# Edge groups with a window of their own width, and the tensor pass's one-hots on ScalarE

## The diff under test

Each group gets a width of its own, `REACHES[group]`: the nodes that 512 edges are expected to span at that place, with five standard deviations and three nodes of room, even, and at most 128. One-hots, products and additions of all passes use it in place of `WIN` and of the fixed 64 of the gate pass. In the tensor pass the one-hot moves from one VectorE operation per group to ScalarE: four `Abs` of (column - relative node) and one `Relu` of (1 - that), made one group ahead. The preparation finds edges past their group's width, and the far pass takes them too.

```diff
+def reach_of(group):
+    nodes = expected_node((group + 1) * GROUP_TILES) - expected_node(group * GROUP_TILES)
+    return min(WIN, 2 * math.ceil((nodes * (1 + 5 / math.sqrt(P * GROUP_TILES)) + 3) / 2))
...
-HOT_WIN = 64
+REACHES = [reach_of(group) for group in range(GROUPS)]
+MOST_REACH = max(REACHES)
+HOT_REACH = max(REACHES[:HOT_GROUPS])
...
 # tensor pass, ScalarE
+            def one_hots(q):
+                if q >= 1:
+                    act.wait_ge(hot_made, q)
+                if q >= 2:
+                    act.wait_ge(summed, q - 1)
+                for t in range(GROUP_TILES):
+                    ins = nc.scalar.activation(apart[:, t, 0:REACHES[q]], iota[:, 0:REACHES[q]], ACT.Abs, scale=-1.0,
+                                               bias=cols(rel, q * GROUP_TILES + t, 1))
+                ins.then_inc(apart_made, 1)
+                act.wait_ge(apart_made, q + 1)
+                nc.scalar.activation(hot[:, q % 2, :, 0:REACHES[q]], apart[:, :, 0:REACHES[q]], ACT.Relu, scale=-1.0,
+                                     bias=extra["ones"]).then_inc(hot_made, 1)
             silu(0, 0)
+            one_hots(0)
...
                     ins.then_inc(ea0_made, 1)
+                    if q + 1 < GROUPS:
+                        one_hots(q + 1)
                     for t in build.turns(q, BUILD_TURNS):
 # tensor pass, TensorE
+                    pe.wait_ge(hot_made, q + 1)
                     pe.wait_ge(operands_made, q + 1)
...
-                            ins = nc.tensor.matmul(sums[:, r, a * WIN:(a + 1) * WIN], prod[:, r, t, :], hot[:, r, t, :],
+                            ins = nc.tensor.matmul(sums[:, r, a * WIN:a * WIN + REACHES[q]], prod[:, r, t, :], hot[:, r, t, 0:REACHES[q]],
 # tensor pass, VectorE
-                    into = cols(region, start, WIN)
-                    nc.vector.tensor_tensor(into, into, sums[:, r, a * WIN:(a + 1) * WIN], ALU.add).then_inc(added, 1)
+                    into = cols(region, start, REACHES[q])
+                    nc.vector.tensor_tensor(into, into, sums[:, r, a * WIN:a * WIN + REACHES[q]], ALU.add).then_inc(added, 1)
...
-                nc.vector.tensor_tensor(hot[:, r, :, :], iota[:].unsqueeze(1).broadcast_to([P, GROUP_TILES, WIN]),
-                                        cols(rel, q * GROUP_TILES, GROUP_TILES).unsqueeze(2).broadcast_to([P, GROUP_TILES, WIN]),
-                                        ALU.is_equal).then_inc(hot_made, 1)
 # gate pass: sigmoid, product, gating (slot products and additions alike)
-                    ins = nc.scalar.activation(hot_sig[:, r, t, :], at_ps[:, 0:WIN], ACT.Sigmoid, bias=rows[:, h, t, P:P + 1])
+                    ins = nc.scalar.activation(hot_sig[:, r, t, 0:reach], at_ps[:, 0:reach], ACT.Sigmoid, bias=rows[:, h, t, P:P + 1])
...
-                    nc.tensor.matmul(sums[:, r, 0:WIN], rows[:, h, t, 0:P], hot_sig[:, r, t, :],
+                    nc.tensor.matmul(sums[:, r, 0:reach], rows[:, h, t, 0:P], hot_sig[:, r, t, 0:reach],
...
-                nc.vector.tensor_tensor(hot_sig[:, r, :, :], hot[:, r, :, :], hot_sig[:, r, :, :],
+                nc.vector.tensor_tensor(hot_sig[:, r, :, 0:reach], hot[:, r, :, 0:reach], hot_sig[:, r, :, 0:reach],
...
 # mean passes (one-hots, scaling and additions alike)
-                            ins = nc.tensor.matmul(sums[:, r, a * P:(a + 1) * P], rows[:, h, t, at:at + P], hot[:, r, t, :],
+                            ins = nc.tensor.matmul(sums[:, r, a * P:a * P + reach], rows[:, h, t, at:at + P], hot[:, r, t, 0:reach],
...
 # preparation
+            nc.vector.tensor_tensor(past_reach.rearrange("p (g t) -> p g t", t=GROUP_TILES),
+                                    rel[:, 0:TILES].rearrange("p (g t) -> p g t", t=GROUP_TILES),
+                                    reach_bc[:].unsqueeze(2).broadcast_to(shape), ALU.subtract)
+            nc.vector.tensor_scalar(in_reach, rel[:, 0:TILES], WIN - 0.5, None, ALU.is_le)
...
+            nc.vector.scalar_tensor_tensor(far.beyond[:], past_reach, -0.5, in_reach, ALU.is_ge, ALU.mult)
...
-            nc.vector.tensor_scalar(far.any[:], top[:], float(WIN), None, ALU.is_ge)
+            nc.vector.tensor_scalar(far.any[:], top[:], -0.5, None, ALU.is_ge)
```

More of the change, by code:

```diff
@@ L1091, in tensor_pass @@
         rows = s.sb("rows", [P, RING, GROUP_TILES, width])
-        hot = s.sb("hot", [P, 2, GROUP_TILES, WIN])
+        hot = s.sb("hot", [P, 2, GROUP_TILES, MOST_REACH])
         sums = s.ps("sums", [P, 2, 512])
         gathered = gathers.sems
+        apart = s.sb("apart", [P, GROUP_TILES, MOST_REACH])
+        apart_made = s.sem("apart_made")
         hot_made, operands_made = s.sem("hot_made"), s.sem("operands_made")
@@ L1302, in gate_pass @@
         rel_half, hot_rel_half = s.sb("rel_half", [P, TILES - HOT_TILES], F16), extra["hot_rel"]
-        hot, hot_narrow = s.sb("hot", [P, 2, G, WIN], BF16), s.sb("hot_narrow", [P, 2, 2, G, HOT_WIN], BF16)
-        hot_sig = s.sb("hot_sig", [P, 2, G, WIN])
+        hot, hot_narrow = s.sb("hot", [P, 2, G, MOST_REACH], BF16), s.sb("hot_narrow", [P, 2, 2, G, HOT_REACH], BF16)
+        hot_sig = s.sb("hot_sig", [P, 2, G, MOST_REACH])
         reaches, rank = s.sb("reaches", [P, 2, 3, G, SLOTS + 1], BF16), s.sb("rank", [P, 3, G, SLOTS], BF16)
@@ L1314, in gate_pass @@
         dense_ps, gate_ps = s.ps("dense", [P, 1024]), s.ps("gate", [P, 1024])
-        slots_at, hot_slots_at, own_at = P, (2 * P, 2 * P + HOT_WIN), P
+        slots_at, hot_slots_at, own_at = P, (2 * P, 2 * P + HOT_REACH), P
         gathered = gathers.sems
@@ L1410, in _ @@
                 act.wait_ge(gathered[h], gathers.count(h, G * (j // RING) + tiles_of(HOT_GROUPS + j)))
+                reach = REACHES[HOT_GROUPS + j]
                 for t in range(G):
-                    ins = nc.scalar.activation(hot_sig[:, r, t, :], at_ps[:, 0:WIN], ACT.Sigmoid, bias=rows[:, h, t, P:P + 1])
+                    ins = nc.scalar.activation(hot_sig[:, r, t, 0:reach], at_ps[:, 0:reach], ACT.Sigmoid, bias=rows[:, h, t, P:P + 1])
                 ins.then_inc(sig_made, 1)
@@ L1422, in at_dst @@
                     pe.wait_ge(own_stored, owns_before(j))
-                nc.tensor.matmul(at_ps[:, 0:WIN], extra["w_dst"], cols(x, base, WIN),
+                reach = REACHES[HOT_GROUPS + j]
+                nc.tensor.matmul(at_ps[:, 0:reach], extra["w_dst"], cols(x, base, reach),
                                  start=True, stop=True).then_inc(at_made, 1)
@@ L1470, in _ @@
                 pe.wait_ge(operands_made, j + 1)
+                reach = REACHES[HOT_GROUPS + j]
                 for t in range(G):
-                    nc.tensor.matmul(sums[:, r, 0:WIN], rows[:, h, t, 0:P], hot_sig[:, r, t, :],
+                    nc.tensor.matmul(sums[:, r, 0:reach], rows[:, h, t, 0:P], hot_sig[:, r, t, 0:reach],
                                      start=(t == 0), stop=(t == G - 1))
-                for c, _ in enumerate(beside(j)):
+                for c, g in enumerate(beside(j)):
                     at = hot_slots_at[c]
                     for t in range(G):
-                        nc.tensor.matmul(sums[0:SLOT_ROWS, r, at:at + HOT_WIN], slot_in[:, r, 2 * c, t, :],
-                                         hot_narrow[:, r, c, t, :], start=(t == 0), stop=(t == G - 1))
+                        nc.tensor.matmul(sums[0:SLOT_ROWS, r, at:at + REACHES[g]], slot_in[:, r, 2 * c, t, :],
+                                         hot_narrow[:, r, c, t, 0:REACHES[g]], start=(t == 0), stop=(t == G - 1))
                 for t in range(G):
-                    ins = nc.tensor.matmul(sums[0:SLOT_ROWS, r, slots_at:slots_at + WIN], slot_in[:, r, 1, t, :],
-                                           hot[:, r, t, :], start=(t == 0), stop=(t == G - 1))
+                    ins = nc.tensor.matmul(sums[0:SLOT_ROWS, r, slots_at:slots_at + reach], slot_in[:, r, 1, t, :],
+                                           hot[:, r, t, 0:reach], start=(t == 0), stop=(t == G - 1))
                 ins.then_inc(summed, 1)
@@ L1491, in one_hots @@
                 for c, g in enumerate(beside(j)):
-                    nc.vector.tensor_tensor(hot_narrow[:, r, c, :, :], iota_half[:, 0:HOT_WIN].unsqueeze(1).broadcast_to([P, G, HOT_WIN]),
-                                            hot_rel_half[:, g * G:(g + 1) * G].unsqueeze(2).broadcast_to([P, G, HOT_WIN]),
+                    shape = [P, G, REACHES[g]]
+                    nc.vector.tensor_tensor(hot_narrow[:, r, c, :, 0:REACHES[g]], iota_half[:, 0:REACHES[g]].unsqueeze(1).broadcast_to(shape),
+                                            hot_rel_half[:, g * G:(g + 1) * G].unsqueeze(2).broadcast_to(shape),
                                             ALU.is_equal)
-                nc.vector.tensor_tensor(hot[:, r, :, :], iota_half[:, 0:WIN].unsqueeze(1).broadcast_to([P, G, WIN]),
-                                        rel_half[:, at:at + G].unsqueeze(2).broadcast_to([P, G, WIN]),
+                reach = REACHES[HOT_GROUPS + j]
```

(84 more changed lines are left out.)

## The program it belongs to

```
# tensor layer: per edge, products of the gathered row with weights made from edge features
h = silu(edge_attr_10 @ W_fc1 / sqrt(10));  w = h @ W_fc2 / sqrt(100)
agg = segment_sum(products(w, y[src], edge_attr_4), dst)
# gate layer
att = sigmoid(x[src] @ W_a + x[dst] @ W_b + b)
agg = segment_sum((x[src] @ W_msg + b_msg) * att, dst)
# (a sort layer, twice, and then four mean layers)
agg = segment_sum(z[src], dst);  mean = agg / max(count, 1)
```

## The kernel as it stood

| what | value |
|---|---|
| median of three runs (lowest to highest) | 4468.11 us (4461.34 to 4468.12) |
| the profiled execution's own time | 4461.86 us |
| its span | 4460.0 us |
| TensorE busy | 3282.6 us (74%) |
| GpSimd busy | 2920.5 us (65%) |
| VectorE busy | 2620.2 us (59%) |
| ScalarE busy | 1291.9 us (29%) |
| granted TensorE clock, mean | 0.864 of full speed |

### Its profile

One profiled execution on the slowest core, in us unless ns is written; L12 is line 12 of the kernel. 1 busy time (PEld: TensorE's weight loads), 2 busy tenths in 40 slices (PEclk: granted clock), 3 DMA queues, 4 the chain that ended last, 5 costly groups with the idle time before them and its releaser, 6 DMA issues. The chain is left out here.

```text
span 4460.0 us, 67023 instructions
## 1 busy us (share of the span) xinstructions
PE 3282.6 (74%) x21947; PEld 2289.3 (51%) x22049; DVE 2620.2 (59%) x7485; ACT 1291.9 (29%) x2767; POOL 2920.5 (65%) x2851
## 2 busy tenths in 40 slices
PE   1677776777677777764553547997999789996986
PEld 1666565666555444432332234554666566664554
DVE  5788877787665777755666763335333443435233
ACT  1334334444424444434342340002110120112112
POOL 2777776666534767735756756764777567774775
PEclk7899998999898999985555568998999899998998
DMA  5224465567963444404444467773888568884875
GB/s 183 78 66 94 75 95 94 81 99 105 113 120 91 107 103 110 106 9 88 79 84 84 83 108 249 243 224 135 262 257 263 174 232 260 262 261 160 262 236 177
DMA packets 470428, 659.17 MB, mean 148 GB/s; under 512 B 108649, under 2 KB 335122, under 8 KB 469318
## 3 DMA queue, kind: packets, MB, share of 16 engines
q1 hardware_dynamic: 356294, 377.19, 34.1%
q0 software_dynamic: 113792, 277.69, 23.7%
HBM read 542.17 MB, written 112.46 MB: 147 GB/s over the span
## 5 line engine op out<-in xcount | busy, mean ns | idle before, releaser
L1688 POOL DMA_INDIRECT pass_rows<-table_sage,src_idx x1136 | 1107.9, 975 | 367.0 <-issue 343.5
L1145 POOL DMA_INDIRECT pass_rows<-table_tensor,src_idx x784 | 827.4, 1055 | 350.2 <-issue 227.2
L1747 PE MATMUL pass_dense_ps<-x 128*128 128x512 f16 x2352 | 542.9, 383 | 30.4 <-DMA x<-table_sage 30.2
L2608 POOL DMA_INDIRECT sort_rows<-table_sort,slot_idx x392 | 395.6, 1009 | 185.0 <-issue 117.0
L1366 POOL DMA_INDIRECT pass_rows<-table_gate,src_idx x338 | 372.1, 1101 | 176.8 <-issue 94.7
L1747 PE MATMUL pass_dense_ps<-rb 128*128 128x512 f16 x2058 | 426.6, 362 | 25.0 <-DMA rb<-table_sage 23.9
L1771 PE MATMUL pass_sums_ps<-pass_hot,pass_rows 128*128 128x128 bf16 x5472 | 354.4, 220 | 65.0 <-DMA pass_rows<-table_sage,src_idx 52.4
L1806 DVE TENSOR_TENSOR pass_scaled_sums<-pass_sums_ps,rc 128x128 f32<-128x128 f32 x340 | 83.2, 286 | 510.9 <-PE pass_sums_ps L1771 510.6
L1771 PEld LDWEIGHTS pass_sums_ps<-pass_hot,pass_rows 128*128 128x128 bf16 x5472 | 325.9, 98 | 100.5 <-issue 85.5
L1747 PEld LDWEIGHTS pass_dense_ps<-x 128*128 128x128 bf16 x2352 | 224.9, 99 | 275.2 <-DMA x<-table_sage 31.8
L1224 PE MATMUL pass_sums_ps<-pass_hot,pass_prod_a 128*128 128x128 f32 x1568 | 239.7, 301 | 142.0 <-DVE rd L1034 141.5
(11 more groups left out here) (374 smaller groups left out, 6444.4 us busy)
## 6 DMA issues: line engine op xcount, KB each, us to landing
rb<-dense SPq DMA_DIRECT2D x98, 512.0 KB
x<-dense SPq DMA_DIRECT2D x196, 256.0 KB
x<-table_sage SPq DMA_DIRECT2D x196, 192.0 KB
dense<-re SPq DMA_DIRECT2D x11, 3136.0 KB, 27.5
rb<-dense SPq DMA_DIRECT2D x98, 296.0 KB
pass_counts<-dense SPq DMA_DIRECT2D x98, 256.0 KB
rb<-table_sage SPq DMA_DIRECT2D x196, 96.0 KB
table_sage<-x SPq DMA_DIRECT2D x24, 768.0 KB
```

The costliest lines, as they stand in the source:

```text
L1145: nc.gpsimd.indirect_dma_start(rows[:, h, t, :], None, table, bass.IndirectOffsetOnAxis(ap=idx[:, at:at + 1], axis=0)).then_inc(gathered[h ...
L1688: nc.gpsimd.indirect_dma_start(rows[:, h, t, :], None, table, bass.IndirectOffsetOnAxis(ap=idx[:, at:at + 1], axis=0)).then_inc(gathered[h ...
L1747: ins = nc.tensor.matmul(dense_ps[:, a * most_cols + at:a * most_cols + to], table_ring[:, k, from_table:from_table + P], counts_ring[:, k ...
L2608: nc.gpsimd.indirect_dma_start(rows[:, b, j, :], None, table, bass.IndirectOffsetOnAxis(ap=slot_idx[:, at:at + 1], axis=0)).then_inc(gathe ...
```

## Forecast, written ahead of the run

It took GpSimd's gathers as the bound, in the tensor pass partly also the loop VectorE, TensorE, ring. 4468 - 80 (tensor) - 40 (gate) - 15 (last passes) + 5 (preparation) = 4338 us, 8 times in 10 between 4255 and 4430.

## Timing with the edit

Change in run time: +1.4%.

The changed kernel took 4528.82 us (median of 10 runs, 4480.07 to 4572.35) against 4459.4 us for the kernel before (10 runs, 4450.27 to 4468.12). Two of the changed kernel's ten runs lie over 1.5% above its fastest and count as slow; the ratio, 1.0135 with a 95% interval of 1.0103 to 1.0167, is taken from the fast runs: slower by 1.35%, about 60 us. The profiled execution took 4536.03 us, its span is 4534.1 us, its mean granted TensorE clock 0.791 (0.864 before).

What follows compares the result with a forecast made beforehand.

Steps and rivals of the forecast that it cites:

- 80 ns off each narrowed product, 0.6 us of TensorE a group: Tensor pass: eight float32 products a group, 300 ns each at 128 columns, shrink; 0.6 us of a 6.1 us group.
- the sum: Whole kernel: 4468 - 80 (tensor pass) - 40 (gate pass) - 15 (last passes) + 5 (preparation) = 4338 us.
- The rival forecast of 4546 us: Tensor pass costs 0.5 us more per group, gate pass wins half: 4468 + 98 - 20; slower given 0.11.
- Most of the 118.6 us that the gathers wait for the sums was to come back: minus 80 us: Tensor pass: a shorter loop of VectorE, TensorE and ring cuts gathers' waiting for ring slots, minus 80 us.
- The gate pass, minus 40 us: Gate pass: gathers and issue gaps take 372.1 + 94.7 of 549 us; narrower work wins only from the rest, minus 40.
- the mean passes, minus 15 us: Four last passes: narrower products win only tails, minus 15 us.
- The mean passes are held by the gathers: Four last passes: GpSimd runs back to back, 1107.9 us busy, 343.5 of 367.0 us idle being issue.

## Looking back

### Why the prediction was wrong

The forecast was 4338 us, faster by 130 us, 80 of them in the tensor pass; the kernel came out slower by 1.35%, about 60 us, and the tensor pass lost 131 us. The main cause: in the tensor pass the products narrowed from 128 to between 4 and 82 columns, TensorE's granted clock fell from 0.92 to 0.56 (220 to 420 us) and to 0.75 (820 to 1020 us), and TensorE became the engine that sets the pace. With nothing but the 128 columns put back, over zeros, and everything else of the change left in, the clock rose to 0.94 and 0.97 and the kernel took 4344.85 us, 0.9794 of the kernel before.

- **80 ns off each narrowed product, 0.6 us of TensorE a group.** This step failed. A product of 128 columns was taken to be paced by its columns, from eight products of 300 ns a group. The trace has sixteen records a group, two for each product, and 300 ns is the length of a record that overlaps its neighbours. Eight records take 1.06 us at 128 columns and 1.04 us at 14, with eight weight loads in 0.97 us both times; over the pass they start 112 ns apart at the upper clock level at every width. Fewer columns had nothing to win; that the loads are what paces them fits these rows, and no run varied the loads. The Trainium skill, "TensorE: Matmul & The Clock Gate", section "Back-to-back issue gap", says that in a stream of pairs the spacing is set by both operations; the trace agrees (0.97 us of loads under 1.04 us of products).
- **The clock was not in the sum at all.** Nothing in the forecast asked what taking columns from TensorE would do to its granted clock. In the stretch from 220 to 420 us TensorE showed 144.7 of 200 us busy at 0.92 before and 191.3 us at 0.56 after, with fewer matmuls done. Eight records took 1.87 us at the lower level, and the layer's unchanged weight products beside them went from 287 to 368 ns in the mean. The same Trainium skill page, section "What's actually happening", says that the default state is throttled and that activity releases the throttle. The trace agrees in part: the throttle follows from what TensorE is given (0.94 with the columns of zeros, 0.56 without), but the busy time that the profile shows did not tell the two apart as the sentence would suggest (191.3 of 200 us at 0.56, 149.1 at 0.94).
- **The rival forecast of 4546 us** said that ScalarE's one-hots would delay its evictions and activations and so lengthen the tensor pass. It named the right pass and sign and came near the measured time by luck, for its mechanism is not the cause. With these one-hots back on VectorE and the products left narrow, the kernel still took 1.0148 of the time before. With them on ScalarE and wide products the kernel was 24 us faster than with the old tensor pass (4344.85 against 4368.53 us), so they did not lengthen it.
- **Most of the 118.6 us that the gathers wait for the sums was to come back: minus 80 us.** That was wrong too, the clock apart. With wide products and ScalarE's one-hots the gathers still waited 117.9 us for the sums, against 90.5 us with the old tensor pass on the same chip, and the pass was 14 us shorter. What shortened it was the gathers themselves: 784 of them took 791.7 us, against 831.0 us. The forecast had counted them as fixed, at their median of 947 ns; the mean before was 1055 ns, and it is this surplus that shrank.
- **The gate pass, minus 40 us, and the mean passes, minus 15 us.** The sizes came near: 36 and 25 us by the traces. The reasons did not hold, so that is luck. In the gate pass the idle time stayed (176.8 us before, 182.1 after), and the gathers shortened from 372.1 to 331.6 us, a part that had been counted as fixed. In the mean passes, where only tails were to be won, the gathers shortened from 1107.9 to 1090.6 us and their issue gaps from 343.5 to 338.1 us, which is most of the 25.
- **The mean passes are held by the gathers**, as was said: TensorE's narrow products fell there from 354.4 to 215.2 us of busy time, and GpSimd went on back to back (338.1 of 366.8 us idle being issue). These products' waits for gathered rows took up most of the difference, 52.4 us before and 148.2 after.

### What to carry to other kernels

Before narrowing a matmul, look at what paces it: here the weight loads under it took as long as the products, fewer columns won nothing, and they cost the clock. Take the pace from the distance between starts, not from the length of one record. When a change takes work from TensorE in a stage whose granted clock is near 1, price the stage at both clock levels, and read the clock by stage rather than the mean of the kernel (0.791 against 0.864 hid a fall to 0.56). A high busy share at a low clock with fewer instructions done is a slow engine, not a fuller one.

### What the runs showed of the hardware

Work that computes nothing made the kernel faster. Streaming zeros for the columns beyond each group's width kept the granted clock at 0.94 and 0.97, where without them it was 0.56 and 0.75, and took the kernel from 1.0135 to 0.9794 of the time before, each against the kernel before that was measured beside it. That the added columns were zeros did not keep the clock from rising. In the gate pass the narrow products went with a lower clock too (0.91 to 0.93 before, 0.86 to 0.89 after, by stretches of 100 us in its middle), and the pass was 36 us shorter all the same: there the fall did not make TensorE the limit.

Gathers on GpSimd got shorter when VectorE had less to do. In the gate pass their mean went from 1101 to 981 ns while VectorE's busy time in the pass fell from 377 of 530 us to 304 of 495 us. In the tensor pass it went from 1060 ns (one-hots on VectorE at full width, 0.69 us a group) to 1010 ns with these on ScalarE and the additions narrower, on the same chip. With narrow one-hots on VectorE, in a pass that TensorE slowed, it was 1011 ns, so moving them off VectorE was not needed for it. The Trainium skill, "GPSIMD Engine Reference", section "1. Specifications", says that GpSimd shares its SBUF interfaces with VectorE and names instructions with two SBUF inputs, as these one-hots are, among those that contend. The traces fit that; no run isolated it.
